# A Mamba-2 block: y turned by transposing transfers, D x partly on TensorE, root mean squares by pairs

### What does this kernel compute?

```python
xn = (x - mu) * rsqrt(var + 1e-05) * ln_w + ln_b          # x: (8, 256, 64, 64), over 256 channels
z, xBC, dt = split(einsum('bchw,dc->bdhw', xn, in_proj_w)) # 512, 640, 8
xBC = silu(depthwise_conv3x3(xBC, conv_w) + conv_b)
xs, Bm, Cm = split(xBC)                                    # 512 = 8 heads x 64; 64; 64; L = 4096 tokens
dt = softplus(dt + dt_bias)
y = ssd(xs * dt, dt * -exp(A_log), Bm, Cm)                 # scan along the tokens
y = y + D * xs
y = y * silu(z)
y = y * rsqrt(mean(y * y, axis=-1) + 1e-05) * rms_w
return x + einsum('bld,cd->blc', y, out_proj_w)            # turned back to (8, 256, 64, 64)
```

### What does the change do?

- After normalising, ScalarE writes a chunk of y to `t_ps` instead of back to SBUF. It is split there into fp16 halves `yh`, by ScalarE and VectorE as before but with the tokens still on the partitions. One transposing transfer from the SyncE queue then writes the chunk (128 tokens by 2 x 512) into `ynt`. TensorE's four transposes per chunk go.
- For heads 0 to 3, TensorE adds D x inside the product `y_ps`, by products of `xs` with a diagonal matrix (four calls of 128 columns in a chunk). VectorE's `dx` and GpSimd's add then cover only heads 4 to 7, half as wide.
- Logarithm and exponential of the root mean square are made for two chunks at once.
- The convolution's bias goes in with the first tap, so that one silu covers the four tiles of x.
- The pieces of the decay sums are placed with fewer transfers: six for each of the three pieces instead of sixteen. SyncE's program is unrolled.
- The calls of every step are in a new order on all engines. TensorE's is shown; the others are left out.

```diff
+            def place(t, a):
                 n = t - 1
                 if n.exists:
-                    for name, ready, a in (("hi_placed", "acs_hi", 0), ("mid_placed", "acs_mid", 1),
-                                           ("lo_placed", "acs_lo", 2)):
-                        sp.wait_ge(sem[ready], count(ready, n))
-                        for c in range(CH):
-                            for i in range(2):
-                                to, of = a * HEADS + i * HH, c * HEADS + i * HH
-                                sp.dma_start(sum_s[to:to + HH, i, n.j % 2, c * P:(c + 1) * P],
-                                             pieces[of:of + HH, a, :]).then_inc(dma[name][0], 16)
-                        for h in range(HEADS):
-                            to = (PIECES + a) * HEADS + h
-                            sp.dma_start(sum_q[to:to + 1, n.j % 2, :, h % HH, :],
-                                         pieces[h:CH * HEADS:HEADS, a, :]).then_inc(dma[name][1], 16)
+                    name, ready = (("hi_placed", "acs_hi"), ("mid_placed", "acs_mid"), ("lo_placed", "acs_lo"))[a]
+                    sp.wait_ge(sem[ready], count(ready, n))
+                    sp.wait_ge(sem["d_done"], count("d_done", n - 1, 3))
+                    for c in range(CH):
+                        sp.dma_start(sum_s[a * HEADS:(a + 1) * HEADS, n.j % 2, c * P:(c + 1) * P],
+                                     pieces[c * HEADS:(c + 1) * HEADS, a, :]).then_inc(dma[name][0], 16)
+                    sp.dma_start(sum_q[PIECES * HEADS + a:PIECES * HEADS + a + 1, 0:2],
+                                 pieces[0:2 * HEADS, a, :]).then_inc(dma[name][1], 16)
...
+            def turn_y(t, c):
+                n, k = at_c(t, c)
+                if n.exists:
+                    sp.wait_ge(sem["yn_rest"], count("yn_rest", n, k))
+                    if k == 0:
+                        sp.wait_ge(sem["o_done"], count("o_done", n - 2))
+                    sp.dma_start(ynt[:, n.j % 2, :, :, k * P:(k + 1) * P], yh[:, k % 2].rearrange("p a d -> p (a d)"),
+                                 transpose=True).then_inc(dma["y_turned"][k % 2], 16)
...
                 pe.wait_ge(sem["m_ready"], count("m_ready", n, 2 * k + j - 1))
-                pe.matmul(d_ps[:, 0, :], sum_s[:, j, n.j % 2, tok],
-                          sum_q[:, n.j % 2, k].rearrange("p h q -> p (h q)"),
+                pe.matmul(d_ps[:, 0, :], sum_s[0:SROWS, n.j % 2, tok],
+                          sum_q[0:SROWS, k, j * HH:(j + 1) * HH, :].rearrange("p h q -> p (h q)"),
                           start=True, stop=True).then_inc(sem["d_done"], 1)
...
                 for h in range(HEADS):
+                    j = h // 2
+                    skipped = j < XT // 2
+                    if skipped and h % 2 == 0:
+                        for q in (0, P // 2):
+                            pe.matmul(y_ps[q:q + P // 2, 0, j * P:(j + 1) * P],
+                                      xs[:, n.j % 2, j, k * P + q:k * P + q + P // 2], skip_w[:, j, :],
+                                      start=True, stop=False)
                     for q in (0, P // 2):
                         last = pe.matmul(y_ps[q:q + P // 2, 0, h * HD:(h + 1) * HD], em[:, k % 2, h, q:q + P // 2],
-                                         xdt[:, k % 2, h * HD:(h + 1) * HD], start=True, stop=True)
+                                         xdt[:, k % 2, h * HD:(h + 1) * HD], start=not skipped,
+                                         stop=not skipped or h % 2 == 1)
...
-            def y_turn(t, c):
-                n, k = at_c(t, c)
-                if not n.exists:
-                    return
-                pe.wait_ge(sem["yn_ready"], count("yn_ready", n, k))
-                m, q = at_a(t, c)
-                if m.exists:
-                    pe.wait_ge(sem["dx_ready"], count("dx_ready", m, q))
-                else:
-                    pe.wait_ge(sem["ynt_ready"], count("ynt_ready", n, k - 1))
-                for j in range(XT):
-                    last = pe.transpose(t_ps[:, 0, j * P:(j + 1) * P], yb[:, k, j * P:(j + 1) * P], ident[:])
-                last.then_inc(sem["yt_done"], 1)
-
...
+            def square_y(t, c):
+                n, k = at_c(t, c)
+                if n.exists:
+                    act.wait_ge(sem["y_gated"], count("y_gated", n, k))
+                    act.wait_ge(sem["yn_ready"], count("yn_ready", n, k - 3))
+                    act.wait_ge(sem["ss_ready"], count("ss_ready", n, k - 1))
+                    act.activation(junk[:], yb[:, k, :], ACT.Square,
+                                   accum_out=rms[:, k // 2, 0, k % 2:k % 2 + 1]).then_inc(sem["ss_ready"], 1)
             def rms_of(t, c):
                 n, k = at_c(t, c)
                 if n.exists:
-                    act.wait_ge(sem["y_gated"], count("y_gated", n, k))
-                    act.wait_ge(sem["yn_ready"], count("yn_ready", n, k - 2))
-                    act.wait_ge(sem["ss_ready"], count("ss_ready", n, k - 1))
-                    act.activation(junk[:], yb[:, k, :], ACT.Square,
-                                   accum_out=rms[:, k % 2, 0:1]).then_inc(sem["ss_ready"], 1)
+                    p = k // 2
                     act.wait_ge(sem["ss_ready"], count("ss_ready", n, k))
-                    act.activation(rms[:, k % 2, 1:2], rms[:, k % 2, 0:1], ACT.Ln,
+                    act.activation(rms[:, p, 1, :], rms[:, p, 0, :], ACT.Ln,
                                    bias=EPS / YSCALE ** 2, scale=1.0 / (DINNER * YSCALE ** 2)).then_inc(sem["rms_log"], 1)
-                    act.wait_ge(sem["rms_log"], count("rms_log", n, k))
-                    act.activation(rms[:, k % 2, 2:3], rms[:, k % 2, 1:2], ACT.Exp, scale=-0.5).then_inc(
-                        sem["rms_ready"], 1)
+                    act.wait_ge(sem["rms_log"], count("rms_log", n, p))
+                    act.activation(rms[:, p, 2, :], rms[:, p, 1, :], ACT.Exp, scale=-0.5).then_inc(sem["rms_ready"], 1)
             def normalise(t, c):
                 n, k = at_c(t, c)
                 if n.exists:
-                    act.wait_ge(sem["rms_ready"], count("rms_ready", n, k))
-                    act.activation(yb[:, k, :], yb[:, k, :], ACT.Copy, scale=rms[:, k % 2, 2:3]).then_inc(
+                    act.wait_ge(sem["rms_ready"], count("rms_ready", n, k // 2))
+                    m, q = chunk(n, k + 3)
+                    if k % 2:
+                        act.wait_ge(sem["yn_rest"], count("yn_rest", n, k - 1))
+                    elif m.exists:
+                        act.wait_ge(sem["dx_ready"], count("dx_ready", m, q))
+                    else:
+                        act.wait_ge(sem["dx_ready"], count("dx_ready", n))
+                        act.wait_ge(sem["yn_rest"], count("yn_rest", n, k - 1))
+                    act.activation(t_ps[:, 0, :], yb[:, k, :], ACT.Copy, scale=rms[:, k // 2, 2, k % 2:k % 2 + 1]).then_inc(
                         sem["yn_ready"], 1)
-            def turned(t, c):
+            def y_upper(t, c):
                 n, k = at_c(t, c)
                 if n.exists:
-                    act.wait_ge(sem["yt_done"], count("yt_done", n, k))
-                    if k == 0:
-                        act.wait_ge(sem["o_done"], count("o_done", n - 2))
-                    act.activation(ynt[:, n.j % 2, 0, :, k * P:(k + 1) * P],
-                                   t_ps[:, 0, :].rearrange("p (j q) -> p j q", j=XT),
-                                   ACT.Copy).then_inc(sem["yt_hi"], 1)
+                    act.wait_ge(dma["y_turned"][k % 2], turned_all(n, k - 2))
+                    act.wait_ge(sem["yn_ready"], count("yn_ready", n, k))
+                    act.activation(yh[:, k % 2, 0, :], t_ps[:, 0, :], ACT.Copy).then_inc(sem["yn_hi"], 1)
...
-            def silu_x(t, m):
+            def silu_x(t):
                 n = t - 2
                 if n.exists:
-                    if m == 0:
-                        act.wait_ge(sem["yoff_done"], count("yoff_done", n - 2))
-                    if m in VT:
-                        act.wait_ge(sem["conv_step"], count("conv_step", after_conv(n), NT * m + NT - 1))
-                    else:
-                        act.wait_ge(sem["tap_added"], count("tap_added", after_conv(n), NT - 2))
+                    act.wait_ge(sem["ydiag_done"], count("ydiag_done", n - 2))
+                    act.wait_ge(sem["conv_step"], count("conv_step", after_conv(n)))
+                    act.wait_ge(sem["tap_added"], count("tap_added", after_conv(n), NT - 2))
                     r = n.j * ROWS % RING
-                    act.activation(xs[:, n.j % 2, m, :], acc[:, m, r:r + ROWS, :].rearrange("p r w -> p (r w)"),
-                                   ACT.Silu, bias=cb_sb[:, m:m + 1]).then_inc(sem["conv_ready"], 1)
+                    act.activation(xs[:, n.j % 2], acc[:, 0:XT, r:r + ROWS, :].rearrange("p m r w -> p m (r w)"),
+                                   ACT.Silu).then_inc(sem["conv_ready"], 1)
```

(281 more changed lines are left out.)

154 lines of the change are left out of this document (66 added, 88 removed).

### Where does the old version spend its time?

One profiled execution on the slowest core, in us unless ns is written; L12 is line 12 of the kernel. 1 busy time (PEld: TensorE's weight loads), 2 busy tenths in 40 slices (PEclk: granted clock), 3 DMA queues, 4 the chain that ended last, 5 costly groups with the idle time before them and its releaser, 6 DMA issues.

```text
span 2849.2 us, 70975 instructions
## 1 busy us (share of the span) xinstructions
PE 2551.4 (90%) x20997; PEld 1533.5 (54%) x21251; DVE 2646.5 (93%) x4561; ACT 2486.2 (87%) x4904; POOL 2587.4 (91%) x2474
## 2 busy tenths in 40 slices
PE   2689999999999999999999899999999999999987
PEld 1355555555555555555555555555555555555554
DVE  5799999999999999999999999999999999999985
ACT  2698998998998999988998899998998998998885
POOL 3799999999999999999999999999999999999983
PEclk8899999999999999999999999999999999999998
DMA  1010110110110110110110110110110110110000
GB/s 54 24 39 25 47 47 25 47 48 25 47 47 26 47 47 25 47 48 25 47 47 25 48 47 25 47 47 26 47 47 25 47 48 25 47 47 25 32 32 31
DMA packets 78753, 110.71 MB, mean 39 GB/s; under 512 B 28912, under 2 KB 28912, under 8 KB 78192
## 3 DMA queue, kind: packets, MB, share of 16 engines
q1 hardware_dynamic: 78320, 105.63, 11.7%
HBM read 68.86 MB, written 33.55 MB: 36 GB/s over the span
## 4 chain that ended last, share of the span: by engine, by line
POOL 36%; issue 25%; PE 17%; ACT 12%; DVE 7%; SPq 2%; POOLq 1%; ACTq 0%; DVEq 0%; DMA 0%
POOL acc L1157 12%; POOL yb L1079 9%; POOL xc L1079 5%; POOL xd L1079 5%; PE m_ps L327 4%; PE m_ps L405 3%; DVE acc L971 3%; ACT pr L718 3%; PE u_ps L353 3%; POOL sd L1079 2%; PE y_ps L458 2%; ACT yb L647 2%; PE a_ps L353 2%; POOL xn L1079 1%; DVE em L896 1%
## 5 line engine op out<-in xcount | busy, mean ns | idle before, releaser
L1157 POOL TENSOR_TENSOR acc<-acc,pr 128x504 f32<-128x504 f32 (+4 forms) x1104 | 1229.2, 1117 | 88.3 <-ACT pr L718 57.8
L971 DVE SCALAR_TENSOR_TENSOR acc<-u_ps,cw_sb,acc 128x504 f32<-128x504 f32 (+5 forms) x1656 | 1137.1, 692 | 21.8 <-issue 6.5
L718 ACT ACTIVATE pr<-a_ps,cw_sb 128x504 f32<-128x504 f32 (+2 forms) x1024 | 648.0, 675 | 62.7 <-POOL acc L1157 62.0
L405 PE MATMUL m_ps<-ynt,wo_sb 128*128 128x512 f16 x1536 | 355.5, 381 | 36.3 <-ACT rstd L572 32.8
L896 DVE SCALAR_TENSOR_TENSOR em<-d_ps,gm_btok 128x512 f32<-128x512 f32 x512 | 348.5, 681 | 17.9 <-ACT d_ps L626 15.1
L458 PE MATMUL y_ps<-st,ct 128*128 128x256 f32 x992 | 266.0, 391 | 96.5 <-DVE st L929 49.4
L1079 POOL TENSOR_TENSOR yb<-yb,z 128x512 f32<-128x512 f32 x256 | 326.6, 1276 | 20.5 <-DVE yb L913 20.5
L1079 POOL TENSOR_TENSOR yb<-yb,dx 128x512 f32<-128x512 f32 x256 | 327.1, 1278 | 5.6 <-DVE yb L905 5.5
L626 ACT ACTIVATE d_ps<-d_ps 128x512 f32<-128x512 f32 x512 | 298.3, 583 | 22.0 <-PE d_ps L419 14.4
L470 PEld LDWEIGHTS y_ps<-xdt,em 128*64 128x64 f32 x8192 | 266.9, 138 | 77.4 <-issue 67.5
L470 PE MATMUL y_ps<-xdt,em 128*64 128x64 f32 x8192 | 292.5, 224 | 7.4 <-DMA sum_q<-pieces 4.2
(11 more groups left out here) (134 smaller groups left out, 5398.5 us busy)
## 6 DMA issues: line engine op xcount, KB each, us to landing
xb<-in_x SPq DMA_DIRECT2D x64, 512.0 KB, 4.2
xr<-in_x SPq DMA_DIRECT2D x64, 512.0 KB, 4.1
out<-xr SPq DMA_DIRECT2D x64, 512.0 KB, 3.5
sum_s<-pieces SPq DMA_DIRECT2D x1536, 1.0 KB
sum_q<-pieces SPq DMA_DIRECT2D x1536, 1.0 KB
z<-in_w_in SPq DMA_DIRECT2D x1, 1160.0 KB, 5.2
z<-in_w_out SPq DMA_DIRECT2D x1, 512.0 KB, 6.0
cw_sb<-in_conv_w SPq DMA_DIRECT2D x1, 22.5 KB, 4.9
```

The source lines that it names most:

```text
L405: last = pe.matmul(m_ps[:, 0, :], wo_sb[:, a, k, m * P:(m + 1) * P], ynt[:, n.j % 2, b, k, :], start=i + k == 0, stop=i == len(SPLIT) - 1 ...
L718: last = act.activation(pr[:, add % NPR, r:r + nr, u0:u1], src[:, r:r + nr, u0:u1], ACT.Copy, scale=w)
L971: last = dve.scalar_tensor_tensor(dst, src[:, r:r + nr, u0:u1], w, dst, ALU.mult, ALU.add)
L1157: last = pool.tensor_tensor(dst, dst, pr[:, q % NPR, r:r + nr, u0:u1], ALU.add)
```

### How fast was the old version?

| quantity | value |
|---|---|
| time, median of 3 runs | 2852.57 us (2850.82 to 2852.62) |
| profiled execution | 2850.96 us, span 2849.2 us |
| PE busy | 2551.4 us (90%) |
| DVE busy | 2646.5 us (93%) |
| ACT busy | 2486.2 us (87%) |
| POOL busy | 2587.4 us (91%) |
| hardware DMA queue | 78320 packets, 105.63 MB, 11.7% of 16 engines' span |
| chain that ended last, by engine | POOL 36%, issue 25%, PE 17%, ACT 12%, DVE 7% |

### What was predicted before the run?

It took four engines, busy 38.8 to 41.4 us a step, to share the bound. About 1 us off each of 64 steps made 64 us, from 2852.57 to about 2788 us, 8 in 10 between 2705 and 2890 us.

### Faster or slower?

The edit saved 5.4% of the run time.

The kernel after took 2698.57 us (2696.68 to 2699.50) beside 2851.7 us before. The ratio is 0.9462, 95% interval 0.9446 to 0.9479, so the change is 5.4% faster. That is just under the lower end of the stated range, and the gain of 153 us is 2.4 times the 64 us that were forecast.

A forecast was written before the change was run, and what follows sets the result against it.

The forecast's parts named there:

- the stated range: Time of the whole kernel: 2705 to 2890 us, held at 8 in 10, around a predicted 2788 us.
- what the parts cost: Per step: VectorE saves 1.35 us, GpSimd 2.7; TensorE loses 1.8 of transposes and gains 2 to 3.5 of products.
- the step from those parts to the time: GpSimd and VectorE's path shortens 1.3 to 2.7 us a step, TensorE keeps part, leaving about 1 us.
- about 1 us: Expected net gain per step, giving a step of some 41 us and 64 us in all.
- the strongest other side: Skip products run serially, TensorE's waits stay, its 1.7 us a step lands on the end: about 2960 us; slower 0.25.
- a slow transposing transfer: Turning y by a transfer of unknown price, if slow, would likewise give about 2960 us.
- the transfer: Transposing y by transfer adds latency, but the output projection wants it only next step; queue engines 11.7% used.
- the small parts: On ScalarE: half as many logarithms and exponentials save 0.8 us a step, plus unpriced fixed costs of three silu calls.

### Why the prediction came out right in direction and too small

**The main cause.** Before, TensorE had slack that the page's 90% busy hid: it stood idle for 7.6% of the steady stretch from 400 to 2400 us, 3.2 us of a step of 42.63, nearly all of it in waits for VectorE and ScalarE. The change moved half of D x into that gap, which shortened VectorE by 1.08 and GpSimd by 2.18 us a step, and took the transposes of y off TensorE, which would otherwise have become the limit. Runs show both halves. With only the D x part put into the old kernel the time fell from 2851 to 2787.6 us, a step of 41.60 us, and TensorE was then full at 99.3% busy. With the transposes put back into the new kernel and all else kept, the time rose from 2698.6 to 2818.7 us, 1.88 us a step. With D x put back on VectorE and GpSimd instead it rose to 2767.0 us, with those two at 97%. With both parts undone, in the new order, it was 2786.2 us. Not shown is which of VectorE and GpSimd counted: both were nearly full before (95.9% and 94.4%), and no run relieved one alone.

**Nearly right: what the parts cost.** VectorE was to save 1.35 us a step and saved 1.08, since half the width took 407 and not 338 ns; GpSimd was to save 2.7 and saved 2.18, since its half-wide add took 733 ns and not 615 like the product of that width taken as its price. TensorE was to lose 1.8 us and gain 2 to 3.5. The gain was at most 2.4 by the timeline, and 1.9 by busy time when the D x part alone was put into the old kernel. Its busy time a step went from 39.4 us (1848.2 of 2000, times 42.63) to 39.8 us (1975.3 of 2000, times 40.32).

**Wrong: the step from those parts to the time.** The prediction held that no engine had much slack. It let VectorE's and GpSimd's path shorten by 1.3 to 2.7 us and then let TensorE "keep part of it", which left "about 1 us". But TensorE's added work and the saved work of the other two are not on one path, one behind the other. TensorE's idle 3.2 us a step fell to 0.5, because what it had waited for came earlier. These 2.7 us less the 0.4 us of added work are 2.3 us, the fall of the step from 42.63 to 40.32 us. Loads alone come nearer: 39.4 us of TensorE plus the forecast 0.2 to 1.7 us make 39.6 to 41.1 us for the fullest engine. Busy time is only a rough floor, though: with both parts undone in the new order, nearly the same products kept TensorE busy for 40.5 us a step (1941.7 of 2000, times 41.68), and for 39.4 us before. The "about 1 us" is what the D x part brought by itself in the old order (42.63 to 41.60 us). The 1.8 us of transposes were netted against the new products, but they count in full once TensorE is full.

**Wrong: the strongest other side.** It had TensorE's extra 1.7 us land on the end, for 2960 us. TensorE's waits did not stay as they were. That side came true only in part and elsewhere: in the new order with y still turned on TensorE, D x on TensorE cost 32 us (2786.2 to 2818.7 us), where TensorE was at 97% already without it. Its other half, a slow transposing transfer that no row priced, did come true in the old order (next paragraph).

**Half right: the transfer.** It was called harmless because the projection wants it only in the next step. In the kernel after that is so, with 0.2 us of wait in 2000. But the place of the calls makes it so, and the prediction gave the order no term at all. With both parts put into the old order, where the projection follows the last turn closely, the kernel took 3204.9 us. TensorE waited 5.0 us a step for the transfer, and the products behind the wait took 1.8 us longer on average, at a granted clock that fell to 0.50 (1.2 GHz), than their like at 1.00 (2.4 GHz). About half of the wait came from placing transfers that SyncE issued first in that run, an estimate from one step, so not all of it is the order on TensorE.

**Left out: the small parts.** Pairs of chunks and the one silu were counted as ScalarE's savings without a price in the sum. The one silu took 1911 ns where four had taken 721 ns each. Undone in the new order, with y turned on TensorE and D x whole, they cost 30 us (2786.2 to 2816.5 us): a chunk of y comes to TensorE later, and TensorE's wait for it rose from 15.1 to 51.5 us in 2000. Some 35 us more of the difference between that kernel and the one before (2816.5 to 2851 us) belong to the order, the bias in the first tap and the placing transfers; which of them was not tried. These two amounts hold for that case alone: with D x half on TensorE and y turned there, the order and the small parts together cost 31 us (2787.6 to 2818.7 us).

### What carries over to other kernels?

Where several engines are nearly full, price a change by what each engine's load becomes and take the largest as a rough floor of the step; idle time that an engine spends waiting for one that is relieved can go away with it and is not added again. Two moves that each look worthless can be worth much together: here the transfers alone brought 19 us in the new order, D x on TensorE alone cost 32 us, and both together brought 88 us. One fills the engine that the other empties, so try them as a square and not one after the other. A transfer in place of an engine's own call needs its place in the order, on the reading engine and in the queue that issues it, so that its reader comes later than its landing.

### What did the runs show of the hardware?

A transposing transfer of one chunk (128 by 1024 fp16, 256 KB) landed after a median of 3.2 us, beside 4.5 us for a plain load of 512 KB; DMA issues of the kernel after:

```profile
xb<-in_x SPq DMA_DIRECT2D x64, 512.0 KB, 4.5
...
ynt<-yh SPq DMA_TRANSPOSE x256, 3.2
```

Its rate is lower than that of the other transfers. Between the run with the transposes back on TensorE and the kernel after, the queue's packets rose from 78384 to 348720, its bytes from 105.63 to 172.77 MB, and its share from 11.8% of 2817.2 us to 27.7% of 2697.2 us, that is from 332 to 747 us of 16 engines. If the other transfers took as long in both, the 67.1 MB of transposing transfers moved at 162 GB/s, the other 105.6 MB, nearly all between HBM and SBUF, at 318. The Trainium skill (Advanced Engine Details and Errata, X-Bar Transpose (TRN2)) says that transposing transfers are as fast as regular ones; this case shows about half the rate, and the measurement decides.

GpSimd's add of 128 by 256 elements in place took 733 ns where its product of the same width took 615 in the same run, so the width alone does not price it.

TensorE's granted clock fell during a wait, which made the wait dearer than its length. With both parts in the old order TensorE stood idle for 5.06 us in one step; the granted clock was then 0.50 (1.2 GHz) and twelve products took 5.30 us. Twelve alike took 2.75 us at a granted clock of 1.00 (2.4 GHz).
